# One rank matrix in place of two, a shorter lane sum, an earlier mask copy and a moved comparison

**Profile.** How to read it: one execution, slowest core, us unless ns; L and a number is a source line. 1 busy time by engine, 2 the same in 40 slices (tenths; PEclk the granted TensorE clock), 3 DMA queues, 4 the chain that set the end, 5 groups by cost and what they waited for, 6 DMA issues and landing times.

```text
span 1481.7 us, 43765 instructions
## 1 busy us (share of the span) xinstructions
PE 1364.6 (92%) x13327; PEld 1163.2 (79%) x13327; DVE 1257.3 (85%) x2326; ACT 1255.7 (85%) x2562; POOL 1247.6 (84%) x1229
## 2 busy tenths in 40 slices
PE   5999999999999999999999999999999999999997
PEld 3787778878778887778887788787878877788776
DVE  6898888988888888888888889888888889898874
ACT  4888888889889888888888888888888888888886
POOL 2888889888888888988888888888988889888896
PEclk9999999999999999999999999999999999999998
DMA  1000000000000000000000000000000000000000
GB/s 33 6 12 17 15 15 13 11 12 16 15 15 8 15 12 15 15 16 8 12 16 15 15 8 15 12 15 15 15 8 12 15 15 15 9 15 11 9 5 6
DMA packets 52778, 19.46 MB, mean 13 GB/s; under 512 B 36099, under 2 KB 52612, under 8 KB 52612
## 3 DMA queue, kind: packets, MB, share of 16 engines
q1 hardware_dynamic: 52612, 16.94, 4.5%
HBM read 12.73 MB, written 4.19 MB: 11 GB/s over the span
## 4 chain that ended last, share of the span: by engine, by line
PE 37%; ACT 27%; issue 17%; POOL 9%; DVE 8%; ACTq 1%; DVEq 0%; SPq 0%; POOLq 0%; DMA 0%
PE D L944 20%; ACT D L425 9%; ACT relu L432 9%; POOL total L345 4%; PE pa L904 3%; PE D L954 3%; ACT slot L405 3%; DVE run L692 3%; POOL half L347 3%; DVE pick L682 2%; PE pa L920 2%; DVE pick L670 2%; DVE relu L709 1%; PE pv L930 1%; PE pv L929 1%
## 5 line engine op out<-in xcount | busy, mean ns | idle before, releaser
L944 PE MATMUL D<-uv,pick 128*128 128x192 f16 x8192 | 824.8, 247 | 54.7 <-ACT D L425 34.3
L944 PEld LDWEIGHTS D<-uv,pick 128*128 128x128 bf16 x8192 | 682.8, 98 | 165.8 <-issue 58.3
L425 ACT ACTIVATE D<-minus_u 128x768 f32<-128x768 f32 x640 | 520.0, 813 | 100.3 <-DVE relu L709 73.0
L692 DVE SCALAR_TENSOR_TENSOR run<-D,run 128x768 f32<-128x768 f32 x512 | 486.0, 949 | 44.7 <-PE D L944 41.0
L432 ACT ACTIVATE relu<-D 128x768 f32<-128x768 f32 x384 | 308.8, 804 | 89.6 <-PE D L944 77.2
L345 POOL TENSOR_TENSOR total<-total,relu 128x384 f32<-128x384 f32 x256 | 295.7, 1175 | 86.8 <-ACT relu L432 78.7
L339 POOL TENSOR_TENSOR total<-relu 128x384 f32<-128x384 f32 x256 | 269.9, 1075 | 60.2 <-DVE relu L709 51.7
L675 DVE TENSOR_SCALAR pick<-slot 128x2048 bf16<-128x2048 bf16 x256 | 242.9, 950 | 0.0
L692 DVE SCALAR_TENSOR_TENSOR run<-D,empty 128x768 f32<-128x768 f32 x128 | 122.1, 954 | 88.7 <-ACT empty L456 35.4
L347 POOL TENSOR_TENSOR half<-total 128x384 f32<-128x384 f32 x128 | 170.3, 1331 | 10.1
L358 POOL TENSOR_TENSOR half<-half,run 128x384 f32<-128x384 f32 x128 | 154.5, 1207 | 2.3 <-issue 2.3
(11 more groups left out here) (149 smaller groups left out, 1777.2 us busy)
## 6 DMA issues: line engine op xcount, KB each, us to landing
adj_in<-in_adj_dram SPq DMA_DIRECT2D x32, 256.0 KB, 2.7
x_in<-in_x_dram SPq DMA_DIRECT2D x32, 128.0 KB, 2.2
out_dram<-y SPq DMA_DIRECT2D x128, 32.0 KB, 1.5
w1a<-in_L_gnn_W_dram SPq DMA_DIRECT2D x1, 48.0 KB
w1b<-in_L_gnn_W_dram SPq DMA_DIRECT2D x1, 48.0 KB
w_top<-in_L_gnn_W_dram SPq DMA_DIRECT2D x1, 24.0 KB
w_low<-in_L_gnn_W_dram SPq DMA_DIRECT2D x1, 24.0 KB
w_uv<-in_L_gnn_b_dram SPq DMA_DIRECT2D x1, 0.8 KB
```

Source lines behind the costliest of these rows:

```text
L425: nc.scalar.activation(D[buffer(c)][:, :, 0:H], minus_u[q][:].unsqueeze(1).to_broadcast([P, CS, H]), ACT.Copy, scale=-1.0).then_inc(u_set, 1)
L692: return nc.vector.scalar_tensor_tensor(out=run[q][:], in0=D[buffer(c)][:, :, 0:H], scalar=0.0, in1=with_, op0=ALU.max, op1=op)
L944: last = pe.matmul(d[:, PER_BANK * k + s, 0:H], one_hot, uv[q][:, t, H:2 * H], start=False, stop=not alone and s == PER_BANK - 1 and t == ...
```

**Starting point.**

| what | before |
|---|---|
| median of 3 runs | 1482.34 us (1480.93 to 1483.84) |
| the profiled execution, own time | 1483.45 us |
| its span | 1481.7 us |
| granted TensorE clock, mean | 0.996 |
| TensorE matmul busy (PE) | 1364.6 us, 92% |
| VectorE busy (DVE) | 1257.3 us, 85% |
| ScalarE busy (ACT) | 1255.7 us, 85% |
| GpSimd busy (POOL) | 1247.6 us, 84% |
| chain that ended last | PE 37%, ACT 27%, issue 17%, POOL 9%, DVE 8% |
| one-hot comparison of four ranks (L675) | x256, mean 950 ns |
| subtraction of one-hots (L682) | x64, mean 1546 ns |

**Computes.**

```python
mask = (adj > 0.0).astype(x.dtype)                    # 128 x 128 x 128, about 1/4 ones
W1a, W1b = (W1[:F], W1[F:])                           # F = 64, H = 192
xj_proj = x @ W1a
diff = x[:, :, None, :] - x[:, None, :, :]
h = relu(xj_proj[:, :, None, :] + diff @ W1b + b1)
hm = einsum('bjkh,bjk->bjh', h, mask)
deg = sum(mask, axis=-1)
y = hm @ W2 + deg[..., None] * b2
out = layernorm(x + y)
```

**Modification.** A rank came from two matmuls that add up in PSUM, with a triangle of ones and with 256 times the identity; now one matmul with one matrix, 255 times the identity plus the triangle, whose diagonal is 256. The sum over lanes loses three matmuls (a copy of the lane counts, and the two that made degree / 4 - 8), and two VectorE operations compute the same from SBUF. In the fourth graph of a batch ScalarE copies the lanes' mask before it writes u for chunk 8, not after. And in PICK_AT the place (2, 5) is gone and (3, 5) is new: the subtraction "-6" moves to (2, 7), "-3" to (3, 1), comparison 4 to (3, 3), comparison 5 to (3, 5); the others stay.

```diff
-    PICK_AT = ((1, 5), (1, 7), (1, 8), (2, 1), (2, 3), (2, 5), (2, 7), (3, 1), (3, 3), (3, 7))
+    PICK_AT = ((1, 5), (1, 7), (1, 8), (2, 1), (2, 3), (2, 7), (3, 1), (3, 3), (3, 5), (3, 7))
-    AWAY = 256.0
+    AWAY = 255.0
...
@@ ScalarE, batch
+                    if later and gi == 3:
+                        copy_mask_l(n + 1)
                     set_u(b, q, 8)
...
-                    if later and gi == 3:
-                        copy_mask_l(n + 1)
...
@@ VectorE
-            nc.vector.tensor_scalar(away_b[:], ident[:], AWAY, None, ALU.mult).then_inc(const, 1)
+            nc.vector.scalar_tensor_tensor(out=rank_b[:], in0=ident[:], scalar=AWAY, in1=below[:], op0=ALU.mult,
+                                           op1=ALU.add).then_inc(const, 1)
...
-                nc.vector.tensor_tensor(slots_f[:], pv[:, G:2 * G], full[:], ALU.max).then_inc(placed, 1)
+                nc.vector.scalar_tensor_tensor(out=slots_f[:], in0=lanes_b[:], scalar=float(BASE // CS), in1=full[:],
+                                               op0=ALU.add, op1=ALU.max).then_inc(placed, 1)
...
-                nc.vector.tensor_tensor(fewer[p][:], pv[:, 3 * G:4 * G], slots_f[:], ALU.subtract).then_inc(placed, 1)
+                nc.vector.scalar_tensor_tensor(out=fewer[p][:], in0=degree[p][:], scalar=1.0 / CS, in1=slots_f[:],
+                                               op0=ALU.mult, op1=ALU.subtract).then_inc(placed, 1)
...
@@ TensorE, count_neighbours
-                pe.matmul(pv[:, 0:G * N], below_b[:], mask_t[:], start=True, stop=False)
-                pe.matmul(pv[:, 0:G * N], away_b[:], mask_t[:], start=False, stop=True).then_inc(rank_ready, 1)
+                pe.matmul(pv[:, 0:G * N], rank_b[:], mask_t[:], start=True, stop=True).then_inc(rank_ready, 1)
...
@@ TensorE, sum_lanes
-                pe.matmul(pv[:, G:2 * G], ident_b[:], lanes_b[:], start=True, stop=True)
-                pe.matmul(pv[:, 2 * G:3 * G], ones_b[:], lanes_b[:], start=True, stop=True)
-                pe.matmul(pv[:, 3 * G:4 * G], quarter_b[:], degree[p][:], start=True, stop=False)
-                pe.matmul(pv[:, 3 * G:4 * G], ones_b[0:1], chunks_b[:], start=False, stop=True)
+                pe.matmul(pv[:, G:2 * G], ones_b[:], lanes_b[:], start=True, stop=True)
...
@@ TensorE, count_lane_slots
-                pe.matmul(pv[:, 0:G * N], below_b[:], mask_l[:], start=True, stop=False)
-                pe.matmul(pv[:, 0:G * N], away_b[:], mask_l[:], start=False, stop=False)
+                pe.matmul(pv[:, 0:G * N], rank_b[:], mask_l[:], start=True, stop=False)
```

More of the change, by code:

```diff
@@ L60, in gnn_layer @@
     FAR = -64.0
-    AWAY = 256.0
+    AWAY = 255.0
     ADDS = 9
-    CONSTS = 17 + OC
+    CONSTS = 16 + OC
     TOP = 2.0 ** -13
@@ L81, in gnn_layer @@
         minus_b = sb("minus_b", [P, P], BF16)
-        away_b = sb("away_b", [P, P], BF16)
+        rank_b = sb("rank_b", [P, P], BF16)
         ones_b = sb("ones_b", [P, P], BF16)
@@ L85, in gnn_layer @@
         node = sb("node", [P, 1], F32)
-        quarter_b = sb("quarter_b", [P, P], BF16)
-        chunks_b = sb("chunks_b", [1, G], BF16)
         lane_slots = sb("lane_slots", [1, G, N], BF16)
@@ L311, in _ @@
             nc.gpsimd.memset(w2_mean[:], 0.0).then_inc(pool_const, 1)
-            nc.gpsimd.memset(chunks_b[:], -float(BASE // CS)).then_inc(pool_const, 1)
             for m in range(OC):
                 nc.gpsimd.memset(limits[:, :, m], float(BASE + m * CS)).then_inc(pool_const, 1)
-            pool.wait_ge(pool_const, 11 + OC)
+            pool.wait_ge(pool_const, 10 + OC)
             nc.gpsimd.affine_select(out=ident[:], in_=ident[:], compare_op=ALU.not_equal, fill=1.0, base=0,
@@ L482, in _ @@
             act.wait_ge(pool_const, CONSTS)
-            act.wait_ge(const, 12)
+            act.wait_ge(const, 11)
             copy_mask_t(0)
@@ L573, in _ @@
             nc.vector.tensor_scalar(w2_low[:], w2_low[:], 0.5, None, ALU.mult).then_inc(const, 1)
-            nc.vector.tensor_scalar(quarter_b[:], ident[:], 1.0 / CS, None, ALU.mult).then_inc(const, 1)
             nc.vector.tensor_scalar(centre[0:F], ident[0:F, 0:F], 0.5, -0.5 / F, ALU.mult, ALU.add).then_inc(const, 1)
             nc.vector.memset(centre[F:F + 1], 0.0).then_inc(const, 1)
-            dve.wait_ge(const, 12)
+            dve.wait_ge(const, 11)
             nc.vector.tensor_reduce(pad[0:F + 1, 0:1], w_uv[:], AX.X, ALU.max,
@@ L614, in copy_scale @@
                 wait(dve, degree_done, n - 1)
-                nc.vector.tensor_copy(scale[p][:], pv[:, 5 * G:7 * G]).then_inc(scale_done, 1)
+                nc.vector.tensor_copy(scale[p][:], pv[:, 3 * G:5 * G]).then_inc(scale_done, 1)
             def make_mask(n, p):
@@ L640, in place_lanes @@
                 wait(dve, beyond_done, n)
-                nc.vector.tensor_scalar(full[:], pv[:, 2 * G:3 * G], float(P), float(OC), ALU.is_gt,
+                nc.vector.tensor_scalar(full[:], pv[:, G:2 * G], float(P), float(N // CS), ALU.is_gt,
                                         ALU.mult).then_inc(placed, 1)
                 wait(dve, o_step, G * (OC + 1) * (n - 1))
-                nc.vector.tensor_reduce(lanes_i[p][:], pv[0:1, 2 * G:3 * G].unsqueeze(2), AX.X,
+                nc.vector.tensor_reduce(lanes_i[p][:], pv[0:1, G:2 * G].unsqueeze(2), AX.X,
                                         ALU.max).then_inc(placed, 1)
                 wait(dve, rank_l_ready, n)
-                nc.vector.tensor_scalar(first_b[:], pv[:, 4 * G:5 * G], float(CS), None, ALU.mult).then_inc(placed, 1)
+                nc.vector.tensor_scalar(first_b[:], pv[:, 2 * G:3 * G], float(CS), None, ALU.mult).then_inc(placed, 1)
                 dve.wait_ge(placed, 6 * n + 1)
@@ L848, in sum_lanes @@
                 pe.matmul(pv[:, 0:G], below_b[:], lanes_b[:], start=True, stop=True)
-                pe.matmul(pv[:, G:2 * G], ident_b[:], lanes_b[:], start=True, stop=True)
-                pe.matmul(pv[:, 2 * G:3 * G], ones_b[:], lanes_b[:], start=True, stop=True)
-                pe.matmul(pv[:, 3 * G:4 * G], quarter_b[:], degree[p][:], start=True, stop=False)
-                pe.matmul(pv[:, 3 * G:4 * G], ones_b[0:1], chunks_b[:], start=False, stop=True)
-                pe.matmul(pv[:, 4 * G:5 * G], below_b[:], lanes_b[:], start=True, stop=False)
-                pe.matmul(pv[:, 4 * G:5 * G], minus_b[:], lanes_b[:], start=False, stop=True)
+                pe.matmul(pv[:, G:2 * G], ones_b[:], lanes_b[:], start=True, stop=True)
+                pe.matmul(pv[:, 2 * G:3 * G], below_b[:], lanes_b[:], start=True, stop=False)
+                pe.matmul(pv[:, 2 * G:3 * G], minus_b[:], lanes_b[:], start=False, stop=True)
                 pe.wait_ge(top_done, 6 * (n + 1))
-                pe.matmul(pv[:, 5 * G:7 * G], ones[0:G], scales[:], start=True, stop=True).then_inc(place_ready, 1)
+                pe.matmul(pv[:, 3 * G:5 * G], ones[0:G], scales[:], start=True, stop=True).then_inc(place_ready, 1)
             def own_lanes(n):
@@ L1011, in _ @@
             pe.wait_ge(pool_const, CONSTS)
-            pe.wait_ge(const, 12)
+            pe.wait_ge(const, 11)
             for c in range(3):
```

**Outcome.** Slower: a run takes 2.1% more time than it did.

The changed kernel took 1512.38 us (median of 4 runs, 1511.11 to 1518.95) against 1482.15 us for the kernel before: a ratio of 1.0211, 95% interval 1.0197 to 1.0225. It is about 30 us slower, where 29 us faster was forecast.

The account below looks back on a forecast made before the run. TensorE, busy 92% of the span, was taken to bound most of a batch. Savings of 21 + 11 + 19 = 51 us, counted at a little over half, 29 us, gave 1453 us, range 1436 to 1474 us.

Parts of the forecast that it names:

- TensorE bounds most of a batch, so 0.67 us of its work taken out of each batch is 21 us.: Rank and lane-sum matmuls on TensorE, busy 92%: removing them saves 0.67 us a batch, 21 us over 32 batches.
- The mask copy one place sooner saves the 11.1 us wait.: Fourth graph: ScalarE's mask copy before the write for chunk 8 ends the lanes' rank's wait, 11.1 us in all.
- One operation less in the third graph takes away most of the 18.6 us wait for VectorE.: Third graph, chunk 7: one of VectorE's four pick operations fewer removes most of TensorE's wait, 18.6 us in all.
- A little over half of 51 us comes out.: Whole kernel: of the 51 us ceiling (21 + 11 + 19), 29 us was counted as saved, giving 1453 us.
- The strongest way to the other side is the comparison at chunk 5 of the fourth graph, 1493 us.: Fourth graph: comparison delays chunk 6's sum and next u by 0.95 us, VectorE pacing; 1493 us; slower over 0.2%: chance 0.08.
- The other engines are at 84 to 85%, and part will return as waits: Other engines: part of TensorE's saving returns as waits for u or a sum, so 29 of 51 us counted.

**Why the prediction was wrong.**

The forecast was 1453 us, range 1436 to 1474; it measured 1512.38, a ratio of 1.0211 to the kernel before. Two steps failed: the sum has no term for the branch that closes TensorE's loop, and it counts work taken from TensorE as time. The first is the main cause of the loss. TensorE runs its program as a loop over two batches, and the branch that closes it takes 1.63 us before and 2.96 us after, 13 times, because the shorter body moved the branch from slot 54 to slot 34 of a block of 256 instructions (a slot is the place of one instruction). Loading the loop of the changed kernel 20 slots further on, with no other edit, brought the branch to 1.68 us and the kernel from 1512.38 to 1487.65 us, from 1.0211 to 1.0018 times the kernel before.

How the loss divides, from the starts of the passes in the two profiled executions (spans 1509.6 and 1486.4 us, 23 us apart): over the twelve passes between the first and the last, a pass takes 92.60 us on average in the changed kernel, and 90.67 with its loop 20 slots on. Eight of the twelve are near 92.04 us, 1.37 over, which is the branch: 16 us for twelve. The other four touch most of the half clock, and are 7 us longer together.

The kept traces show what the branch waits for. The queue for instructions moves nine packets of 16 KB in a pass, and the last of them starts near the branch: by the median 0.44 us after the branch began in the changed kernel (slot 34), 0.63 us before it with this kernel's loop 20 slots on and 0.86 us before it in the kernel before (both slot 54), and 3.9 and 4.5 us before it with the two loops 80 slots on (slots 114 and 134). In the six kernels with the branch at slot 34 or 54, each of the 78 branches ended 1.34 to 1.54 us after the end of that packet; with 80 slots the packet had ended 2.9 us or more before the branch did, and the branch took 0.37 and 0.45 us. So the branch waits for this packet, read here as the one with the loop's head, and 20 slots more in front of the branch let it start 1.1 us earlier in the changed kernel.

Point by point:

- "TensorE bounds most of a batch, so 0.67 us of its work taken out of each batch is 21 us." The sizes were read rightly and the matmuls went, but the step from work to time failed. With both loops placed 80 slots on, where the branch takes 0.37 and 0.45 us, the changed kernel (1480.33 us) is 3 us slower than the one before (1477.27 us). At 92% busy TensorE is the busiest engine and yet does not set the length of a batch here: it waits at fixed points for VectorE and ScalarE, and comes to those points sooner. Where the three small matmuls went, its wait for u grew from 0.17 to 0.3 us.
- "The mask copy one place sooner saves the 11.1 us wait." The wait went. With the old places for the one-hots, the other edits in and the loop 20 slots on, the fourth graph took 10.57 us in place of 11.22, as the waits read before promised, and the first graph of the next batch took 12.20 in place of 11.53. The 0.65 us came back whole: in that first graph TensorE waited 1.16 us for u, 0.57 before.
- "One operation less in the third graph takes away most of the 18.6 us wait for VectorE." Missed. The third graph became 0.4 us shorter, but by its wait for u; the wait for VectorE kept its 0.55 us, and the fourth graph got another like it. The move alone, in the kernel before, gave 1489.84 us, 0.3% slower. Nor was it one comparison of 0.95 us that the fourth graph got: the longer subtraction came to it as well (1.88 us in the third graph, 1.72 there), and the comparison at (3, 3) took 1.31 us in place of 0.86. By the mean durations in the two traces VectorE's work on the one-hots went from 5.08 to 3.24 us in the third graph and from 2.82 to 4.83 us in the fourth.
- "A little over half of 51 us comes out." With the branch down to under 0.5 us in both kernels, none of it did.
- "The strongest way to the other side is the comparison at chunk 5 of the fourth graph, 1493 us." A real effect but a small one (0.3%); the outcome was worse than that, and for another reason. "The other engines are at 84 to 85%, and part will return as waits" was the right worry, at far too small a size.

The lengths of the graphs of a pass, from the starts of the transposes of x in TensorE's timeline, each the mean of eleven passes. A transpose stands behind chunk 1, so the eighth length runs over the closing branch:

| us, graph of the pass | 1 | 2 | 3 | 4 | 5 | 6 | 7 | 8 | sum |
|---|---|---|---|---|---|---|---|---|---|
| before | 10.80 | 10.58 | 11.32 | 11.22 | 11.53 | 10.58 | 11.36 | 12.93 | 90.33 |
| changed | 11.05 | 10.54 | 10.94 | 11.58 | 11.92 | 10.55 | 10.98 | 15.09 | 92.64 |
| changed, loop 20 slots on | 10.79 | 10.54 | 10.94 | 11.59 | 11.94 | 10.54 | 10.99 | 13.35 | 90.69 |
| the same, old places for the one-hots | 11.05 | 10.54 | 11.36 | 10.57 | 12.20 | 10.55 | 11.40 | 13.13 | 90.81 |
| before, new places for the one-hots | 10.84 | 10.58 | 10.90 | 11.81 | 11.79 | 10.59 | 10.95 | 13.23 | 90.69 |
| before, loop 80 slots on | 11.54 | 10.60 | 11.31 | 11.23 | 11.49 | 10.61 | 11.36 | 11.58 | 89.72 |

The changed kernel and the one with the old places have part of the half clock in graph 1. Everything else outside the eighth is exchange: with the change graphs 3 and 7 gain 0.4, and graphs 4 and 5 lose 0.4 each. With the loop 80 slots on, graph 1 of the kernel before is 0.7 us longer, 0.58 of it a new wait for u, so about half of what the branch gave back was lost again. Graphs 2 and 6, out of which three small matmuls of 0.23 us went, are 0.04 us shorter. In graph 5 TensorE waits 0.95 us at chunk 5 (0.57 before) for the u that ScalarE can write only when VectorE has read chunk 2, and VectorE comes to that behind four comparisons of the lanes and the sum of chunk 0. That sum in turn waited for a ScalarE result, the term of the empty slots, in 37 places before and in 59 after. Which of the two engines one would have to shorten for a batch to become shorter was not tried.

That a taken branch waits where its target has to be fetched is what the Trainium skill says on the page "Runtime: NRT & Kernel Launch", section "Instruction fetch mechanics". The runs agree: each long branch here ended behind a packet of instructions, the same instructions took 1512 us at one place and 1480 us at another, and in the kernel before a loop head that left 20 slots of its block paid one packet more a pass, its matmuls starting 3.13 us after those of the first.

What stays open is what starts that packet. That it starts the earlier, the more slots of the last block lie in front of the branch, fits a fetch that is asked for when TensorE enters the last block; this is inferred and not shown. The place is not all: in the changed kernel with the old places and its loop 20 slots on, the branch took 2.16 us at slot 54, and there the packet started from 0.54 us before the branch to 0.45 us after it. What delayed it was not tried.

**What to carry to other kernels.**

Look at a loop's closing branch in the sequencer's rows before and after any edit. Where it takes microseconds, as on TensorE here, count how many instructions the edit adds to or takes from the body: twenty fewer cost 25 us here, and moving the head by 80 slots gave 7 us to the kernel before for nothing. Test an edit with the branch placed out of harm in both kernels, or its place will be taken for its worth. And an engine that is busy 92% but waits at the same few points in every round need not set the round, as here: before counting its saved work as time, follow the wait that it meets next.

**What the runs showed of the hardware that was not expected.**

- Two loops with nearly the same body had a closing branch of 0.37 to 3.03 us on TensorE, by the place of the branch in its block (medians); on the other four engines it is 0.05 to 0.07 us. The long ones all ended 1.34 to 1.54 us after a 16 KB packet of instructions.
- A jump to a head 20 slots short of its block's end pays twice: behind the first closing branch 3.07 us of pause, eight matmuls, 2.31 us of pause.
- In the changed kernel a pause of about 3 us at the branch was followed in four of 13 cases by a stretch at 0.50 of the granted clock. In three kernels whose pauses there were 1.1 to 1.9 us (the kernel before, the one with the new places alone, and the changed one with its loop 20 slots on) none was. The length of the pause does not decide it alone: in the changed kernel with the old places and its loop 20 slots on the clock fell behind five pauses, four of 1.9 to 2.2 us and one of 3.1, and in the kernel before with its loop 80 slots on it fell once behind a wait of 1.30 us. The kernel with two pauses behind every branch had a mean clock of 0.960, and was 78 us slower in all.
- The same comparison of 2048 columns on VectorE takes 0.68 us at some places of the batch and 1.31 us at others (means over the changed kernel's batches at (3, 5) and (3, 3)). Why was not tried.
- More than half of what the branch cost at 1.6 us was no loss of time: taking 16.6 us of it away made the kernel 7 us faster.
